# Two accumulation tables for even and odd blocks, and another order of the groups' preparation, in a graph-attention and mixture-of-experts kernel

## The chip, the cores and the metric

The kernel runs as one program on one core of a Trainium2 chip. The metric is the device time of one execution in microseconds (us), as a median over runs. Engines are named as in the profile: PE (matmul) and PEld (its weight load), DVE, ACT, POOL and SP; SPq and ACTq are the DMA issues of SP and ACT.

## The reference

There are 6250 nodes with 256 features and 100000 edges, sorted by their end node. Cut to what matters:

```python
# first layer: graph attention
h_src = layernorm(x) @ W_src                  # 4 heads x 64
p = exp(leaky_relu(a_src[src] + a_dst[dst]) - max over the node)
out = segment_sum(p * h_src[src], dst) / segment_sum(p, dst) + bias
x1 = x + prelu(layernorm(out) * gamma + beta)
# second layer: 8 experts, each row goes to its 2 best
n2 = layernorm(x1); logits = n2 @ Wg + bg + bias
w = softmax(top2(logits))
x_out = x1 + sum over the 2 experts of w * (relu(n2 @ W1[e] + b1[e]) @ W2[e] + b2[e])
```

## The kernel before, in words

The program has three parts. The first (to 124 us of the profiled execution) normalises x and makes the table `h_src_table`. The second, the edge part (124 to 1150 us), walks over 98 pieces of 1024 edges: POOL gathers 8 x 128 rows of the table for each piece (L655) into one of six `msg` buffers, DVE weighs them and selects, PE sums them by node. SP loads `row_b`, the nodes of a piece, two pieces ahead (L613, L626), through its own DMA queue. POOL may go on to piece s+5 when piece s has been used up (`msg_used`, L653).

The third part (1150 us to the end) is the one that changes most. The 49 tiles of 128 nodes are seven groups g of seven tiles. For each group DVE, ACT and PE do the preparation: `scale_sums`, `add_bias`, `row_stats`, `row_root` (a Newton inverse root, 14 small DVE operations in a chain), `first_norm` on ACT, `affine` (gamma, then beta), `negative_part`, `positive_part`, and the addition of x (`add_x`: on DVE for groups 0 and 1, as an accumulating DMA issued by POOL at L1081 for the others). That gives x1, which SP stores in the table `acc_dram` (L1019). PE then transposes each tile (`columns`) and multiplies it by the gate's weights (`gate`); DVE does statistics again, `row_root(g, 1)`, `choose_first`, `choose_second`, `shares` and `places`; PE counts in `ranks`; ACT writes the normalised rows in `second_norm`. `places` ends with the row numbers `slot_i` (L1349), and `block_table` (L1351 to L1400) works out which block of 128 sorted rows belongs to which expert. POOL then scatters the group's rows, two copies of each of seven tiles, so 14 indirect DMAs (L1089), into `x_sorted`, three for each step of the order below, right behind `add_block` of that step.

The experts work on 105 blocks of 128 rows of `x_sorted`: 7 blocks can start after group 0 is placed, 14 more after each of groups 1 to 5, and the last 28 after group 6 (`KBLK`, `BASE` = 0, 7, 21, 35, 49, 63, 77). For block b: SP loads it (`load_block`, L1028, one queue, in order), PE transposes it (`x_columns`), ACT and DVE split it into a high and a low part (`x_high`, `x_low` L1404), PE does `first_layer`, ACT the relu, PE `hidden_columns`, ACT and DVE split again, PE `second_layer` (L1548 to L1555), ACT scales the result into `yb` (`y_out_of_bank`, L1180), and POOL adds it into `acc_dram` with an accumulating indirect DMA (`add_block`, L1100). Each of these adds waits until the one before it has landed (L1099), since two blocks may hold the same node. `yb` has four buffers, so y of block b waits for the add of b-4 (L1179); `xb` has eight, so the load of b waits for the add of b-8 (L1038). When all adds have landed, SP and ACT copy `acc_dram` to the output, DRAM to DRAM, seven pieces each (`copy_out`, L1003).

All engines run through one loop of steps n (`STEPS`), written out when the program is built. Step n works on block n - `BLK0`, and `AT[g]` says at which step each operation of group g stands. Within step n, PE does first_layer(b+2), x_columns(b+3), hidden_columns(b+1), second_layer(b); DVE does x_low(b+3), hidden_low(b+1), and then the groups' operations of that step; SP loads block b+5. So for a group whose first block is B, PE needs that block in step B-3 of the block count, and waits there (in order) if it has not come. `places` stands at blocks 3, 14, 26, 40, 54, 68 for groups 1 to 6, that is nine blocks ahead of B for groups 3 to 6. `fill_pads` (L1021) is done by SP in the step of the last group's `places`: it waits for `table_ready`, then issues eight DMAs before the next block's load.

Of the kernel before, what the change touches and what calls it, by code (L numbers as in the profile page):

```python
# [5 lines left out]
F32 = mybir.dt.float32  # L6
# [43 lines left out]
BLK0 = 31  # L50
AT = [dict(scale=0, bias=1, stats=2, stats_b=3, root=4, norm=5, gamma=6, beta=7, neg=8, pos=9, add=10, columns=11,
           again=12, again_b=13, root2=14, second=15, first_expert=16, second_expert=17, shares=18, places=19),
      dict(scale=5, bias=5, stats=15, stats_b=15, root=20, norm=20, gamma=21, beta=22, neg=23, pos=24, add=25, columns=26,
           again=26, again_b=27, root2=28, second=29, first_expert=31, second_expert=32, shares=33, places=34),
      dict(scale=20, bias=20, stats=29, stats_b=30, root=33, norm=33, gamma=34, beta=34, neg=35, pos=35, add=35, columns=38,
           again=38, again_b=39, root2=39, second=40, first_expert=42, second_expert=43, shares=44, places=45)]
for begin in (36, 50, 64, 78):
    AT.append(dict(scale=begin, bias=begin + 1, stats=begin + 2, stats_b=begin + 3, root=begin + 4, norm=begin + 5, gamma=begin + 7,
                   beta=begin + 8, neg=begin + 9, pos=begin + 10, add=begin + 10, columns=begin + 13, again=begin + 13, again_b=begin + 14,
                   root2=begin + 15, second=begin + 16, first_expert=begin + 18, second_expert=begin + 19, shares=begin + 20,  # L60
                   places=begin + 21))
# [13 lines left out]
def inverse_root(nc, variance, roots, root_i, result):  # L75

    v, half_v, square = roots[:, 0, :], roots[:, 1, :], roots[:, 2, :]
# [18 lines left out]
def build_program(nc, x, src_idx, dst_part, dst_row, W_src, W_dst, att_src, att_dst, bias, ln_gamma, ln_beta,  # L96
# [22 lines left out]
    acc_tiles = acc_dram[0:NP_, :].rearrange("(t p) d -> p t d", p=P)  # L119
    x_sorted = nc.dram_tensor("x_sorted", [NX * REGION + NX * P, XW], F32).ap()  # L120
# [6 lines left out]
    with ExitStack() as whole:  # L127
# [37 lines left out]
        x_first = [nc.alloc_sbuf_tensor_at(f"x_first{g}", [P, TG, D], F32, offset=early_at + (g + 1) * ET * ROW * 4) for g in range(DIRECT)]  # L165
        vec_in, x3_in = sem("vec_in"), [sem(f"x3_in{g}") for g in range(DIRECT)]

        with ExitStack() as edge_ctx:
# [393 lines left out]
            with ExitStack() as c:  # L562
# [46 lines left out]
                def _(sp):  # L609
# [4 lines left out]

                    w2_rows = w2_dram.rearrange("p a e k d -> p a (e k) d")
# [281 lines left out]
        with ExitStack() as c:  # L897
# [11 lines left out]
            xTg = nc.alloc_sbuf_tensor_at("xTg", [P, 2, D], F32, offset=X_at)  # L909
# [13 lines left out]
            roots = sb("roots3", [P, 3, TG], F32, c)  # L923
            root_i = sb("root_i3", [P, TG], I32, c)
# [35 lines left out]
            y_done, y_ready, added, copied = sem("y3_done"), sem("y3_ready"), sem("added"), sem("copied")  # L960
# [6 lines left out]
            def pairs_at(n, stage):  # L967

                return [(g, j) for g in range(GRP) for j in range(TG) if AT[g][stage] + j // 2 == n]

# [26 lines left out]
            def copy_out(engine, half):  # L997

                engine.wait_ge(added, 16 * NBLK)
                for g in range(GRP):  # L1000
                    lo = g * TG * P + half * (TG * P // 2)
                    rows = slice(lo, lo + TG * P // 2)
                    engine.dma_start(out[rows, :].rearrange("(a b) d -> a (b d)", b=4), acc_dram[rows, :].rearrange("(a b) d -> a (b d)", b=4)).then_inc(copied, 16)  # L1003

            @block.sync
            def _(sp):
# [21 lines left out]
                def load_block(b):  # L1028
# [8 lines left out]
                    if b >= XB:  # L1037
                        sp.wait_ge(added, 16 * (b - XB + 1))  # L1038
# [25 lines left out]
            def _(pool):  # L1064
# [555 lines left out]
```

## Time and profile before

| | us |
|---|---|
| median of 3 runs | 1910.17 |
| the runs | 1914.36, 1910.17, 1902.10 |
| the profiled execution, its own time | 1905.33 |
| its span, first to last instruction | 1903.7 |
| from the last add's landing (1880.24) to the end of the span | 23.5 |

All rows below are of that one profiled execution; their first column is in us from the start of its span.

### The profile page before, as it was taken

The numbers are of one execution on the slowest core, as the hardware profiler recorded it, in microseconds if no ns is written. First come the engines' busy times: TensorE is split into PE (matmuls) and PEld (weight loads), VectorE is DVE, ScalarE is ACT, GpSimd is POOL, SyncE is SP. The second block draws the span as 40 slices with busy tenths as digits, with TensorE's granted clock in tenths as the row PEclk, the third lists the DMA queues.
The fourth block names the chain that finished last, engine by engine and source line by source line (L and its number), as shares of the span: only waits on it lengthen the run. The fifth ranks groups of instructions, "written<-read, shape, count | busy, mean of one in ns | idle before, by whom it ended". The sixth has DMA issues, their size and how long they took to land. (4 is left out here: it accounts for less than half of the span.)

```text
span 1903.7 us, 29401 instructions
## 1 busy us (share of the span) xinstructions
PE 1299.7 (68%) x7123; PEld 1035.9 (54%) x7124; DVE 1078.3 (57%) x2381; ACT 383.2 (20%) x1013; POOL 1064.4 (56%) x1024
## 2 busy tenths in 40 slices
PE   0845556666777677778877883347776868679990
PEld 0733445445555556566666663236565757567770
DVE  7665545656566666666776777745554646342220
ACT  0730000000000000000000001234343525244440
POOL 0027777777777777777777750442526263543331
PEclk9977878878887878888898996578888879799995
DMA  6235555555555455554555558424525353543335
GB/s 197 78 109 154 152 142 161 160 151 138 154 161 154 143 150 160 153 155 138 154 162 152 138 150 303 151 70 86 119 54 131 56 115 54 111 81 76 59 54 151
DMA packets 154973, 249.35 MB, mean 131 GB/s; under 512 B 37008, under 2 KB 104465, under 8 KB 153832
## 3 DMA queue, kind: packets, MB, share of 16 engines
q0 software_dynamic: 62016, 135.73, 29.6%
q1 hardware_dynamic: 79474, 84.29, 14.4%
q10 hardware_dynamic: 13334, 27.83, 4.4%
q14 instruction: 114, 0.93, 0.1%
q8 instruction: 35, 0.57, 0.1%
HBM read 193.65 MB, written 61.68 MB: 134 GB/s over the span
## 5 line engine op out<-in xcount | busy, mean ns | idle before, releaser
L655 POOL DMA_INDIRECT msg<-h_src_table,idx x784 | 761.7, 972 | 247.2 <-issue 247.2
L875 PE MATMUL ps_agg<-msg,sel_e 128*128 128x260 f32 x2336 | 646.1, 442 | 73.4 <-DVE sel_e L773 73.4
L875 PEld LDWEIGHTS ps_agg<-msg,sel_e 128*128 128x128 f32 x2336 | 511.4, 223 | 186.6 <-DVE sel_e L773 91.5
L1100 POOL DMA_INDIRECT acc_dram<-yb,xb x105 | 167.9, 1599 | 336.0 <-ACT yb L1180 174.8
L749 DVE TENSOR_TENSOR msg<-msg,ps_w 128x2048 f32<-128x2048 f32 x98 | 223.4, 2280 | 0.3 <-ACT ps_w L665 0.3
L773 DVE SCALAR_TENSOR_TENSOR sel_e<-ps_col,block_base,dst_f 128x1024 f32<-128x1024 f32 x146 | 187.2, 1282 | 35.8 <-issue 35.8
L665 ACT ACTIVATE ps_w<-score 128x32 f32<-128x32 f32 x98 | 19.7, 201 | 905.4 <-DVE score L743 905.4
L1404 DVE TENSOR_TENSOR xTl<-ps_x,xTh 128x256 fp32r<-128x256 f32 x105 | 44.4, 423 | 254.2 <-ACT xTh L1174 254.0
L852 PE MATMUL ps_tab<-node_parts,sel_n 128*128 x1168 | 51.4, 176 | 196.1 <-DVE sel_n L716 189.0
L716 DVE TENSOR_SCALAR sel_n<-row_b,node_id 128x1024 bf16<-128x1024 int16 x146 | 69.5, 500 | 182.1 <-issue 177.3
L1089 POOL DMA_INDIRECT x_sorted<-xn,slot_i x98 | 120.2, 1226 | 71.8 <-DVE slot_i L1349 43.4
L852 PEld LDWEIGHTS ps_tab<-node_parts,sel_n 128*128 128x128 bf16 x1168 | 38.8, 98 | 213.7 <-issue 211.1
L1553 PE MATMUL ps_y<-w2h,hh 128*128 x420 | 132.7, 316 | 0.0
L1555 PE MATMUL ps_y<-w2h,hl 128*128 x420 | 121.6, 290 | 0.0
L1554 PE MATMUL ps_y<-w2l,hh 128*128 x420 | 121.4, 289 | 0.0
L1529 PE MATMUL ps_h<-w1h,xTh 128*128 x210 | 95.0, 453 | 36.8 <-DVE xTl L1404 36.5
L1412 DVE TENSOR_TENSOR hl<-ps_t,hh 128x256 fp32r<-128x256 f32 x210 | 79.2, 419 | 58.7 <-ACT hh L1187 58.7
L1174 ACT CAST xTh<-ps_x 128x256 fp32r<-128x256 f32 x105 | 39.0, 371 | 274.8 <-PE ps_x L1515 274.8
L1530 PE MATMUL ps_h<-w1l,xTh 128*128 x210 | 90.1, 429 | 0.0
L1531 PE MATMUL ps_h<-w1h,xTl 128*128 x210 | 89.9, 428 | 0.0
L1553 PEld LDWEIGHTS ps_y<-w2h,hh 128*128 128x128 f32 x420 | 82.5, 197 | 13.3 <-issue 1.6
L1515 PE MATMUL ps_x<-ident,xb 128*128 128x128 f32 x210 | 44.4, 296 | 60.8 <-DMA xb<-x_sorted 60.6
(196 smaller groups left out, 1754.9 us busy)
## 6 DMA issues: line engine op xcount, KB each, us to landing
row_b<-dst SPq DMA_DIRECT2D x98, 256.0 KB, 3.6
xb<-x_sorted SPq DMA_DIRECT2D x105, 129.0 KB, 2.1
msg<-h_src_table,idx POOLq DMA_INDIRECT x784
h<-in_W ACTq DMA_DIRECT2D x32, 256.0 KB, 3.5
w_dram<-w2s SPq DMA_DIRECT2D x32, 256.0 KB
h_src_table<-hs SPq DMA_DIRECT2D x7, 910.0 KB, 4.2
xs<-in_x SPq DMA_DIRECT2D x7, 896.0 KB, 5.7
acc_dram<-S SPq DMA_DIRECT2D x7, 896.0 KB, 4.1
```

Source lines behind the costliest of these rows:

```text
L655: nc.gpsimd.indirect_dma_start(out=msg[u][:, r, :], out_offset=None, in_=table, in_offset=bass.IndirectOffsetOnAxis(ap=idx[:, u, r:r + 1], ...
L749: nc.vector.tensor_tensor(h4, h4, ps_w[:, u % 2, 0:ET * HEADS].rearrange("p (r h) -> p r h", h=HEADS).unsqueeze(3) .to_broadcast([P, ET, H ...
L773: nc.vector.scalar_tensor_tensor(out=sel_e[:, slot, :, :], in0=ps_col[:, 0:P].unsqueeze(1).to_broadcast([P, ET, P]), scalar=block_base[:, ...
L852: m = nc.tensor.matmul(bank[:, r * W:(r + 1) * W], sel_n[:, u % 2, slot, r * P:(r + 1) * P], node_parts[:, bass.ds(b, 1), :], start=False, ...
L875: m = nc.tensor.matmul(ps_agg[:, slot, 0:ROW], sel_e[:, slot, r, :], msg[u][:, r, :], start=r == 0, stop=r == ET - 1)
L1089: nc.gpsimd.indirect_dma_start(out=x_sorted, out_offset=bass.IndirectOffsetOnAxis(ap=slot_i[:, q, j:j + 1], axis=0), in_=xn2[:, q, j, :], ...
L1100: nc.gpsimd.indirect_dma_start(out=acc_dram, out_offset=bass.IndirectOffsetOnAxis(ap=xb[:, b % XB, D + 1:XW].bitcast(I32), axis=0), in_=yb ...
L1529: nc.tensor.matmul(ps_h[:], high, w1h[:, e, k, :], start=k == 0, stop=False)
L1530: nc.tensor.matmul(ps_h[:], high, w1l[:, e, k, :], start=False, stop=False)
L1553: nc.tensor.matmul(ps_y[:, 0:D], high, w2h[:, e, m, :], start=False, stop=False)
L1554: nc.tensor.matmul(ps_y[:, 0:D], high, w2l[:, e, m, :], start=False, stop=False)
L1555: i = nc.tensor.matmul(ps_y[:, 0:D], low, w2h[:, e, m, :], start=False, stop=m == KH - 1)
```

## The change

Blocks with an odd number are added into a second table `odd_dram`, set to zero by a DMA of SP at the start of the edge part. An add now waits for the add two blocks before it, which went to the same table. At the end, `acc_dram` and `odd_dram` are loaded to SBUF group by group (SP and ACT), DVE adds them, and SP stores the sum to the output.

The order: `BLK0` goes from 31 to 33. `places` stands at step 31 for group 1 (ahead of all blocks; it was in block 3's step), and at blocks 13, 27, 41, 55, 69 for groups 2 to 6, that is eight blocks ahead of the group's first block. The preparation of a group is spread anew: `block_table` is a step later than `places`; `row_root` of a group's second norm is computed in one chain with the next group's first norm; `first_norm` comes four steps after its root (for groups 4 to 6) and not in the same step; `choose_second` is directly one step ahead of `places`; `positive_part` and `add_x` of the next group come five steps behind `places` (they were three behind). The tiles of `columns` and `second_norm` are done in three steps (3, 2, 2 tiles; it was 2, 2, 2, 1), with four `xTg` buffers for two. The number of blocks and the work in each are the same.

```diff
-BLK0 = 31
...
+BLK0 = 33
+AT = [dict(scale=0, bias=1, stats=2, root=4, norm=5, gamma=6, beta=7, neg=8, pos=9, add=10, columns=11, again=12, root2=14,
+           second=15, first_expert=16, second_expert=17, shares=18, places=19, table=19),
+      dict(scale=5, bias=5, stats=15, root=20, norm=20, gamma=21, beta=22, neg=23, pos=24, add=25, columns=26, again=26, root2=28,
+           second=29, first_expert=30, second_expert=30, shares=31, places=31, table=33),
+      dict(scale=20, bias=20, stats=34, root=35, norm=35, gamma=37, beta=37, neg=38, pos=38, add=38, columns=41, again=41, root2=42,
+           second=43, first_expert=44, second_expert=45, shares=46, places=46, table=47)]
+for begin in (48, 62, 76, 90):
+    AT.append(dict(scale=begin - 10, bias=begin - 9, stats=begin - 8, root=begin - 6, norm=begin - 2, gamma=begin, beta=begin + 1,
+                   neg=begin + 2, pos=begin + 3, add=begin + 3, columns=begin + 7, again=begin + 7, root2=begin + 8, second=begin + 9,
+                   first_expert=begin + 10, second_expert=begin + 11, shares=begin + 12, places=begin + 12, table=begin + 13))
+AT[3].update(scale=36, bias=39, stats=40)
+THIRDS = ((0, 1, 2), (3, 4), (5, 6))
...
+                    sp.dma_start(odd_dram.rearrange("(a q) d -> a q d", q=16), x[N:N + 16, :].unsqueeze(0).to_broadcast([(NP_ + P) // 16, 16, D])).then_inc(zero_out, 16)
...
-            def copy_out(engine, half):
...
+            def block_added(engine, b):
+
+                engine.wait_ge(added[b % 2], 16 * (b // 2 + 1))
+
+            def odd_buffer(g):
+
+                return X[:] if g % 3 == 2 else xn2[:, g % 3, :, 0:D]
...
                     if b >= XB:
-                        sp.wait_ge(added, 16 * (b - XB + 1))
+                        block_added(sp, b - XB)
...
-                copy_out(sp, 0)
-                sp.wait_ge(copied, 16 * 2 * GRP)
+                def load_even(g):
+                    if g >= 3:
+                        sp.wait_ge(total_out[g % 3], 16 * (g // 3))
+                    sp.dma_start(S[:, g % 3, :, 0:D], acc_tiles[:, g * TG:(g + 1) * TG, :]).then_inc(even_in[g % 3], 16)
+
+                for b in (NBLK - 2, NBLK - 1):
+                    block_added(sp, b)
+                for g in range(3):
+                    load_even(g)
+                for g in range(GRP):
+                    sp.wait_ge(total_ready, g + 1)
+                    sp.dma_start(out_tiles[:, g * TG:(g + 1) * TG, :], S[:, g % 3, :, 0:D]).then_inc(total_out[g % 3], 16)
+                    if g + 3 < GRP:
+                        load_even(g + 3)
...
                     pool.wait_ge(y_ready, b + 1)
-                    if k == 0:
+                    if k <= 1:
                         x1_stored(pool, g)
-                    if b:
-                        pool.wait_ge(added, 16 * b)
+                    if b == 1:
+                        pool.wait_ge(zero_out, 16)
+                    if b >= 2:
+                        block_added(pool, b - 2)
                     nc.gpsimd.indirect_dma_start(
-                        out=acc_dram, out_offset=bass.IndirectOffsetOnAxis(ap=xb[:, b % XB, D + 1:XW].bitcast(I32), axis=0),
-                        in_=yb[:, b % YB, :], in_offset=None, compute_op=ALU.add).then_inc(added, 16)
+                        out=odd_dram if b % 2 else acc_dram, out_offset=bass.IndirectOffsetOnAxis(ap=xb[:, b % XB, D + 1:XW].bitcast(I32), axis=0),
+                        in_=yb[:, b % YB, :], in_offset=None, compute_op=ALU.add).then_inc(added[b % 2], 16)
...
                     if b >= YB:
-                        act.wait_ge(added, 16 * (b - YB + 1))
+                        block_added(act, b - YB)
...
-                copy_out(act, 1)
+                for b in (NBLK - 2, NBLK - 1):
+                    block_added(act, b)
+                for g in range(GRP):
+                    if g >= 3:
+                        act.wait_ge(total_ready, g - 2)
+                    act.dma_start(odd_buffer(g), odd_tiles[:, g * TG:(g + 1) * TG, :]).then_inc(odd_in[g % 3], 16)
...
                     if at["root2"] == n:
-                        row_root(g, 1)
+                        row_root([(k, 0) for k in groups_at(n, "root")] + [(g, 1)])
...
+                    if at["table"] == n:
                         block_table(g)
...
+                for g in range(GRP):
+                    dve.wait_ge(even_in[g % 3], 16 * (g // 3 + 1))
+                    dve.wait_ge(odd_in[g % 3], 16 * (g // 3 + 1))
+                    total = S[:, g % 3, :, 0:D]
+                    nc.vector.tensor_tensor(total, total, odd_buffer(g), ALU.add).then_inc(total_ready, 1)
...
-                    for g, j in pairs_at(n, "columns"):
+                    for g, j in tiles_at(n, "columns")[0:2]:
                         columns(g, j)
```

## Rows read from the trace of the kernel before

**Rows 1.** Waits of 1735 to 1880 us: engine, line, releaser: us in total, times, longest.

```profile
POOL acc_dram L1100 <- DMA acc_dram<-yb,xb: 70.2, 24, 3.2
```

**Rows 2.** Timeline of ACT near the end: start, duration, then idle before and releaser.

```profile
1791.82 0.47 ACT L1180 ACTIVATE yb<-ps_y,xb 128x256 f32<-128x256 f32 x1 [0.64 <-PE ps_y L1555]
1795.71 0.47 ACT L1180 ACTIVATE yb<-ps_y,xb 128x256 f32<-128x256 f32 x1 [0.65 <-PE ps_y L1555]
...
1862.47 0.47 ACT L1180 ACTIVATE yb<-ps_y,xb 128x256 f32<-128x256 f32 x1 [4.05 <-DMA acc_dram<-yb,xb]
```

**Rows 3.** Timeline of all engines, 1872 to 1904 us.

```profile
1876.48 1.55 POOL L1100 DMA_INDIRECT acc_dram<-yb,xb  x1 [2.94 <-DMA acc_dram<-yb,xb]
1880.24 4.53 SPq L1003 DMA_DIRECT2D out_x<-acc_dram  x7
```

**Rows 4.** Timeline of DVE, 1565 to 1656 us (groups 4 to 5).

```profile
1565.87 0.42 DVE L1404 TENSOR_TENSOR xTl<-ps_x,xTh 128x256 fp32r<-128x256 f32 x1 [16.02 <-ACT xTh L1174]
...
1613.57 0.18 DVE L1349 TENSOR_SCALAR slot_i<-slot_f 128x14 int32<-128x14 f32 x1
...
1617.87 0.15 DVE L1394 TENSOR_SCALAR btab<-col 128x1 int32<-128x1 f32 x1
...
1621.77 2.03 DVE L1279 TENSOR_TENSOR S<-S,vec 128x1792 f32<-128x1792 f32 x1
...
1655.17 0.42 DVE L1404 TENSOR_TENSOR xTl<-ps_x,xTh 128x256 fp32r<-128x256 f32 x1 [16.25 <-ACT xTh L1174]
```

**Rows 5.** Timeline of POOL, 1621 to 1646 us.

```profile
1621.84 2.80 POOL L1089 DMA_INDIRECT x_sorted<-xn,slot_i  x1 [0.31 <-issue]
...
1639.84 1.80 POOL L1081 DMA_DIRECT2D S<-in_x  x1
...
1645.21 0.98 POOL L1089 DMA_INDIRECT x_sorted<-xn,slot_i  x1 [0.30 <-issue]
```

**Rows 6.** The chain that ended last, 1384 to 1391 and 1640 to 1656 us: start, us.

```profile
1384.14 2.45 DMA x_sorted<-xn,slot_i
...
1645.21 5.44 DMA x_sorted<-xn,slot_i
```

**Rows 7.** Timeline of ACT: two steps with two tiles of columns each.

```profile
1576.92 0.47 ACT L1180 ACTIVATE yb<-ps_y,xb 128x256 f32<-128x256 f32 x1
...
1582.12 0.47 ACT L1180 ACTIVATE yb<-ps_y,xb 128x256 f32<-128x256 f32 x1
```

**Rows 8.** Timeline of DVE, 1190 to 1352 us: the slots of groups 0, 1 and 2.

```profile
1190.01 0.22 DVE L1311 TENSOR_TENSOR logit<-ps_g,rstd 128x56 f32<-128x56 f32 x1 [0.70 <-PE ps_g L1495]
...
1196.22 0.17 DVE L1349 TENSOR_SCALAR slot_i<-slot_f 128x14 int32<-128x14 f32 x1
...
1262.34 0.17 DVE L1349 TENSOR_SCALAR slot_i<-slot_f 128x14 int32<-128x14 f32 x1
...
1351.99 0.45 DVE L1349 TENSOR_SCALAR slot_i<-slot_f 128x14 int32<-128x14 f32 x1
```

**Rows 9.** Timeline of PE, 1229 to 1295 us.

```profile
1229.90 1.02 PE L1495 MATMUL ps_g<-wg,xTg 128*128 128x8 f32 x4 [0.46 <-ACT xTg L1158]
...
1288.26 0.69 PE L1515 MATMUL ps_x<-ident,xb 128*128 128x128 f32 x2 [24.02 <-DMA xb<-x_sorted]
...
1294.88 0.38 PE L1515 MATMUL ps_x<-ident,xb 128*128 128x128 f32 x2
```

**Rows 10.** Windows: us, busy us of PE, PEld, DVE, ACT, POOL, PE clock, DMA share, GB/s.

```profile
3.00:30.00 27.00, 0.00 (x0) 0.00 (x0) 18.43 (x64) 0.00 (x0) 1.43 (x8) 1.00 0.99 324
1151.90:1168.00 16.10, 0.00 (x0) 0.00 (x0) 14.13 (x37) 3.55 (x7) 0.87 (x6) 0.58 1.01 321
1172.00:1194.00 22.00, 10.14 (x42) 8.47 (x42) 18.19 (x61) 6.83 (x13) 0.00 (x0) 0.50 1.02 416
```

**Rows 11.** Timeline of DVE, 154 us: the first sum added in the edge part.

```profile
154.28 0.41 DVE L758 TENSOR_TENSOR acc<-acc,ps_agg  x1
```

**Rows 12.** Timeline of POOL, 178 us: the first gather of piece 5.

```profile
178.89 0.94 POOL L655 DMA_INDIRECT msg<-h_src_table,idx  x1 [0.30 <-issue]
```

More of the change, by code:

```diff
@@ L49 @@
 XB, YB = 8, 4
-BLK0 = 31
[L51 to L61, printed above, removed]
+BLK0 = 33
[5 more added lines that the diff above has]
+           second=43, first_expert=44, second_expert=45, shares=46, places=46, table=47)]
@@ L75, in inverse_root @@
 def inverse_root(nc, variance, roots, root_i, result):
-    v, half_v, square = roots[:, 0, :], roots[:, 1, :], roots[:, 2, :]
+    v, half_v, square = (roots[:, k] for k in range(3))
     dve = nc.vector
@@ L965, in groups_at, with tiles_at @@
                 return [g for g in range(GRP) if AT[g][stage] == n]
-            def pairs_at(n, stage):
-                return [(g, j) for g in range(GRP) for j in range(TG) if AT[g][stage] + j // 2 == n]
+            def tiles_at(n, stage):
+                return [(g, j) for g in range(GRP) for k, part in enumerate(THIRDS) for j in part if AT[g][stage] + k == n]
             def block_of(n):
@@ new lines, in row_stats, with row_root @@
+                    for j in range(TG):
+                        nc.vector.bn_aggr(meanvar[:, norm, j, :], stats[:, norm, j, :])
+                def row_root(norms):
+                    dve.drain()
+                    for g, norm in norms:
+                        if norm == 1 and g:
+                            dve.wait_ge(xn2_ready, TG * g)
+                        if norm == 0 and g:
+                            dve.wait_ge(n1_done, TG * g)
+                    which = slice(0, 2) if len(norms) == 2 else slice(norms[0][1], norms[0][1] + 1)
+                    inverse_root(nc, meanvar[:, which, :, 1], roots[:, :, which, :], root_i[:, which, :], rstd[:, which, :])
+                    for g, norm in norms:
+                        less, ready = ((nmr1, n1_ready), (nmr, n2_ready))[norm]
+                        nc.vector.scalar_tensor_tensor(out=less[:], in0=meanvar[:, norm, :, 0], scalar=-1.0, in1=rstd[:, norm, :],
+                                                       op0=ALU.mult, op1=ALU.mult).then_inc(ready, 1)
@@ L1420, in prepare @@
                     if at["stats"] == n:
-                        row_stats(g, 0, 0, 4)
-                    if at["stats_b"] == n:
-                        row_stats(g, 0, 4, TG)
-                    if at["root"] == n:
-                        row_root(g, 0)
+                        row_stats(g, 0)
+                    if at["root"] == n and not any(other["root2"] == n for other in AT):
+                        row_root([(g, 0)])
                     if at["gamma"] == n:
@@ L1560, in _ @@
                         pe.wait_ge(wg_ready, 1)
-                    for g, j in pairs_at(n, "columns"):
+                    for g, j in tiles_at(n, "columns")[0:2]:
                         columns(g, j)
@@ L1581, in _ @@
                         second_layer(b)
-                    for g, j in pairs_at(n, "columns"):
+                    for g, j in tiles_at(n, "columns")[2:]:
+                        columns(g, j)
+                    for g, j in tiles_at(n, "columns"):
                         gate(g, j)
```

55 lines of the change are left out of this document (22 added, 33 removed).

## The prediction

> **What bounds the kernel now.** I read the page's slices first, then the waits of the third part, then the timeline engine by engine, and last the chain that ended last. The reader is to see three regimes.
>
> At the end, POOL's adds are a chain. The waits put 70.2 us in 24 waits on the landing of the add before [rows 1]; one add is 1.55 us of issue plus 2.94 us of wait, so 4.5 us a block [rows 3]. ACT shows what PE could do: while `yb` has room, y follows y in 3.9 us (1791.82, 1795.71) and ACT waits for PE; by 1862.47 it waits 4.05 us for an add to land [rows 2]. The last add lands at 1880.24, and the copy to the output fills the 23.5 us left.
>
> Between the groups, POOL's scatters are the bound. Group 5's slots are known at 1613.57, and DVE gets the first block of that group at 1655.17 after an idle of 16.25 us: a stretch of 41.6 us [rows 4] in which PE runs out of blocks while POOL issues 14 scatters, four adds and the accumulating DMA of x, almost without a wait. The other half of a period is paced by steps: from 1565.87 to the slots at 1613.57 are eight steps, 47.7 us [rows 4]. A period of 14 blocks is thus 89.3 us where PE alone would need 54.
>
> At the front, PE waits 24.0 us for block 7, the first of group 1 [rows 9], since group 1's slots come only at 1262.34 [rows 8], in block 3's step.
>
> **Front.** Now group 1 is chosen and placed before the blocks start. Its gates end at 1230.9 [rows 9]; group 0 took 6.2 us from logits to slots [rows 8], so group 1's slots come at 1237 instead of 1262.3. Its 14 scatters, at 1.3 us each, are out by 1256, and block 7 is in SBUF by 1262. The blocks start 5 us later than before (behind the choice), and their first steps carry `block_table` (4.1 us), statistics, the root with the norm in the same step, and the scaling. A step of DVE is 1.9 us up to the end of hidden_low plus what stands behind it; estimates from these durations are 6.5, 5.1, 8.4 and 4.6 us, so x_low(7) comes at 1273, 16.4 us earlier than in the trace (PE had the block at 1288.3 [rows 9]). From there nine steps to group 2's slots: two with two 2.03 us operations (6.0 each), 4.0, one that waits for x's DMA (7.6), three with columns (5.9, 5.3, 5.3), 4.0 and one that ends in `ranks` (6.3), plus 3.8 us to the slots: 54.2 us; it was 62.6. Group 2's slots: 1327 instead of 1352.0 [rows 8], -24.8 us. Ends: -10 (if POOL or SP is late at block 7) and -36 (every step at its lower end).
>
> **Middle.** The stretch from slots to first block loses x's DMA, which is now five steps behind `places` and comes after the stall: 1.8 us of issue and 0.3 of gap [rows 5]. The last scatter landed after 5.44 us where that DMA was queued ahead of it, and after 2.45 us where it was not [rows 6]: 2.7 us more (3.0 at most). And a scatter costs 0.98 us, but 2.80 us beside a 2.03 us operation of DVE (1621.84 beside 1621.77) [rows 4, 5]; `positive_part` now comes after the stall, so three such meetings are left of four: 1.2 us. 41.6 - 2.1 - 2.7 - 1.2 = 35.6 us; I take 35.4 for groups 2 to 5. For group 6 the eight pads of SP come behind a table that is two us later; I take 40. The added waits cost nothing here: add b waits for b-2, which landed a step ago. The four `xTg` buffers are worth nothing by themselves.
>
> By the Trainium skill (SBUF — State Buffer, "SBUF: two separate sides") the port pair of DVE and GpSimd is an exclusive lock, so a scatter would wait for DVE's operation to end: moved operations would then cost or save the whole meeting. The trace agrees in kind, with 1.8 us at most [rows 5]; a full 2 us for the meeting saved would make the stretches 0.8 us shorter each.
>
> Against this, `places` is now eight blocks ahead of its group and not nine, so nine steps lie between the stall's end and the slots. Their price, from x_low to x_low: 6.4 for the first (PE took 6.6 us from transpose to transpose behind a stall [rows 9]), 4.4, 3.9, 4.0, then columns of three tiles 5.9, two tiles 5.2 (a two-tile step takes 5.2 [rows 7]) and 5.3, then 4.0, and 6.3 for the step in which PE waits for `choose_second` before `ranks` (an estimate: 2.4 us on 3.9). With 3.8 to the slots, longer by `shares`, 49.2 us. The step in which ACT waited for the root costs nothing any more, and `block_table` (4.1 us [rows 4]) is hidden in the scatters' stretch. A period becomes 84.7 us, -4.6. From group 2's slots to y of block 89: 4 x 35.4 + 4 x 49.2 + 40 + 60 (15 blocks at 3.9 and 2 us behind x_low of block 77) = 438.4; it was 1795.71 - 1351.99 = 443.7. That is -5.3, small because the ninth step eats the gain. Ends: +38 (steps and stretches as long as before) and -35 (steps at 3.9 where nothing is named).
>
> **End of the blocks.** From y of block 89, 15 blocks at 3.9 us, less some 2.5 us since the last three have no first layer, then 0.7 us and the landing, 3.76 us [rows 3]: 60 us. It was 1880.24 - 1795.71 = 84.5. Two adds in flight need 4.5 us in 7.8, and POOL 1.9 of 3.9. So -24.5; the ends are -25 and 0 (below).
>
> **The sum of the tables.** The copy took 23.5 us for 6.42 MB. Now 2 x 6.42 MB are loaded and 6.42 MB stored, 19.3 MB, in rows of 1 KB. Such loads ran at 324 GB/s and such stores at 321 [rows 10]: 59 us. Nothing of it can start before the last adds, SP holds the next load until the store of three groups before has landed, and DVE's first and the last add (2 us each) and landings stand outside; some of these rates are means with gaps. I take 64 us, +40.5. Ends: 52 (large pieces ran at 416 GB/s [rows 10], 46 us, plus 6) and 74 (10 us of gaps more).
>
> By the Trainium skill (DMA: Bandwidth & Descriptors, "Where 436 GB/s comes from") HBM to SBUF is bound by some 358 GB/s for a core, and SBUF's side by 436. An estimate by these is 54 and 44 us for the bytes, so 5 or 15 us less than my term; the window at 416 GB/s shows that the first is not a hard limit here.
>
> **Zeroing the odd table.** 6.5 MB, DRAM to DRAM, at the start of the edge part. By the copy's rate (6.42 MB in some 20 us) it takes 20 us of all DMA engines, and `row_b` of pieces 2 and 3 queue behind it on SP. POOL is the bound there, and it has slack: piece 5 may be gathered once piece 0 is summed, at 154.7, and POOL comes to it at 178.9 [rows 11, 12], 24 us later. I take 0; the ends are 0 and +20.
>
> **Sum.** 1903.7 - 24.8 - 5.3 - 24.5 + 40.5 = 1889.6 us of span; the execution's own time is 1.6 more than its span, so 1891. It was 1905.33, and that is 4.8 under the median of the runs, 1910.17. I put 1892 as the time to be measured, since either base could be met. A measurement of this kernel tells about 1% from no change, that is under 1891 or over 1929.
>
> **Rivals.**
> A. The sum above: 0.46, with a range of its own of 1878 to 1908.
> B. The last loads stream at 416 GB/s, so the final pass is 52 to 54 us: 1881. For it: the window of the weights. Against it: those pieces are large, and the windows with 1 KB rows show 321 and 324. 0.14. The figure of 436 in the Trainium skill (DMA: Bandwidth & Descriptors, "Where 436 GB/s comes from") would give much the same.
> C. The adds of both tables run one after the other in POOL's queue in spite of the two semaphores, at 4.5 us each: the tail's 24.5 us are not saved, 1916. Against it: POOL's scatters are issued at 1.3 us and all landed 2.45 us behind the last. 0.10.
> D. The other side: the lead that is one step shorter decides. If steps cost what they did (44.7 us in eight, 5.6 each) and the stretch stays 41.6, a period is 41.6 + 9 x 5.6 + 3.8 = 95.8 us. Against my sum that is 5 us in four spans and 6 in three stretches: 1892 + 38 = 1930, slower than before. It decides as soon as the nine steps average over 5.5 us. For it: PE stands still only in the stretch, and the work of the steps is the same in total. Against it: the 8 us step in which ACT waited for the root is gone, and no columns fall into the slow steps behind a stall. 0.12.
> E. The middle gains 15 us more than I think (steps near 3.9 us): 1876. 0.10.
> F. Zeroing holds the gathers up for its whole 20 us: 1912. 0.08.
>
> **Range and chances.** 1866 to 1920 holds all of A to C and E and F and leaves out most of D and the far ends. Faster by over 1% (under 1891): 0.17 of A, all but little of B and E, so 0.40. Slower (over 1929): half of D and a little else, 0.07. The rest is within 1%: 0.53.
>
> **What would show it.** y every 3.9 us to the last block, and POOL's adds waiting for ACT and not for a landing; group 1's slots near 1237 and no wait for block 7; stretches from slots to first block of 35 us, with stalls of PE still there; slots 85 us apart; a final pass of 64 us from the last landing, with DMA share near 1; POOL's gathers at the same times as before. The prediction is wrong if slots are 95 us apart (D), if adds still follow in 4.5 us (C), if the last pass is under 55 us (B), or if the first adds of the edge part shift POOL (F).

## The result, and the profile after

| | us |
|---|---|
| median before | 1910.16 |
| median after | 1926.12 (four runs, 1923.96 to 1928.51) |
| ratio | 1.0092, interval [1.0067, 1.0117] |
| the profiled execution after: its time, its span | 1924.85, 1923.2 |

The kernel became 0.9% slower, where 1892 us was forecast: 34 us over the likeliest case and 6 over the range.

I went through the terms of the sum in order. The end first, since it is plainest: ACT's timeline of the kernel after, then POOL's (start, duration, instruction, idle before it and releaser).

```profile
1794.55 0.47 ACT L1204 ACTIVATE yb<-ps_y,xb 128x256 f32<-128x256 f32 x1 [0.65 <-PE ps_y L1589]
1798.44 0.47 ACT L1204 ACTIVATE yb<-ps_y,xb 128x256 f32<-128x256 f32 x1 [0.64 <-PE ps_y L1589]
...
1853.76 0.47 ACT L1204 ACTIVATE yb<-ps_y,xb 128x256 f32<-128x256 f32 x1 [2.07 <-PE ps_y L1589]
```

```profile
1851.97 1.56 POOL L1124 DMA_INDIRECT odd_dram<-yb,xb  x1 [1.01 <-ACT yb L1204]
1854.51 1.55 POOL L1124 DMA_INDIRECT acc_dram<-yb,xb  x1 [0.98 <-ACT yb L1204]
```

ACT waits for PE to the last block and no longer for an add, as it did in [rows 2], and POOL's last adds wait for ACT, not for a landing as in [rows 3]. Block 89's y stands at 1798.44, the last add lands at 1858.31: 59.9 us where 60 were forecast.

Then the final pass, in DVE's timeline of the kernel after, with SP's stores of the same stretch:

```profile
1867.61 2.03 DVE L1506 TENSOR_TENSOR S<-S,xn 128x1792 f32<-128x1792 f32 x1 [17.14 <-DMA xn<-odd_dram]
...
1889.41 2.03 DVE L1506 TENSOR_TENSOR S<-S,xn 128x1792 f32<-128x1792 f32 x1 [9.27 <-DMA S<-acc_dram]
1899.62 2.03 DVE L1506 TENSOR_TENSOR S<-S,xn 128x1792 f32<-128x1792 f32 x1 [8.19 <-DMA S<-acc_dram]
...
1915.69 2.03 DVE L1506 TENSOR_TENSOR S<-S,xn 128x1792 f32<-128x1792 f32 x1 [6.03 <-DMA S<-acc_dram]
```

```profile
1858.31 2.04 SPq L1071 DMA_DIRECT2D S<-acc_dram  x3
1869.66 0.38 SPq L1079 DMA_DIRECT2D out_x<-S  x1
1880.71 0.36 SPq L1071 DMA_DIRECT2D S<-acc_dram  x1
```

The pass runs from 1858.3 to 1923.2, 64.9 us where 64 were forecast. From the fourth piece on DVE waits 6 to 9 us for a load each time: the fourth load is issued only at 1880.71, when the store of 1869.66 has landed.

The front came out as well. Group 2's slots stood at 1352.0 in [rows 8] and were forecast at 1327. In DVE's timeline of the kernel after they stand at 1329.41:

```profile
1195.72 0.17 DVE L1380 TENSOR_SCALAR slot_i<-slot_f 128x14 int32<-128x14 f32 x1
1235.90 0.17 DVE L1380 TENSOR_SCALAR slot_i<-slot_f 128x14 int32<-128x14 f32 x1
...
1270.98 0.42 DVE L1436 TENSOR_TENSOR xTl<-ps_x,xTh 128x256 fp32r<-128x256 f32 x1 [1.63 <-ACT xTh L1198]
...
1329.41 0.17 DVE L1380 TENSOR_SCALAR slot_i<-slot_f 128x14 int32<-128x14 f32 x1 [0.43 <-issue]
```

Group 1's slots are at 1235.9 (forecast 1237), and `x_low` of block 7 at 1271.0 (forecast 1273) with no wait for the block.

What remains is the middle. A whole period of the kernel after, again DVE's timeline (`x_low` is L1436, the slots L1380):

```profile
1512.28 0.17 DVE L1380 TENSOR_SCALAR slot_i<-slot_f 128x14 int32<-128x14 f32 x1
...
1546.24 0.42 DVE L1436 TENSOR_TENSOR xTl<-ps_x,xTh 128x256 fp32r<-128x256 f32 x1 [16.59 <-ACT xTh L1198]
...
1551.89 0.42 DVE L1436 TENSOR_TENSOR xTl<-ps_x,xTh 128x256 fp32r<-128x256 f32 x1 [1.30 <-ACT xTh L1198]
...
1556.71 0.42 DVE L1436 TENSOR_TENSOR xTl<-ps_x,xTh 128x256 fp32r<-128x256 f32 x1
...
1567.03 0.42 DVE L1436 TENSOR_TENSOR xTl<-ps_x,xTh 128x256 fp32r<-128x256 f32 x1 [7.12 <-ACT xTh L1198]
...
1604.91 0.17 DVE L1380 TENSOR_SCALAR slot_i<-slot_f 128x14 int32<-128x14 f32 x1
```

The stretch from slots to first block is 34.0 us (41.6 in [rows 4]; forecast 35.4). But from that block to the next slots are 58.7 us, where 49.2 were forecast, and one step of it, 1556.71 to 1567.03, takes 10.3 us. The chain that ended last passes through that step (start, duration):

```profile
1551.31 9.57 DMA S<-in_x
1560.88 0.02 issue
1560.89 0.38 SPq L1027
...
1561.77 4.08 DMA xb<-x_sorted
1565.85 0.04 issue
1565.90 0.69 PE ps_x L1549 x2
```

Line 1027 is SP's store of the group's finished x1 (`store_x1`). It waits for the accumulating DMA of x, 9.57 us after that DMA's issue. SP works in order, so the load of the next block (L1048) is issued only behind the store, at 1561.77, and PE gets the block 4.1 us later. x's DMA itself is late because of where `positive_part` stands, in POOL's timeline of the kernel after:

```profile
1551.31 1.72 POOL L1103 DMA_DIRECT2D S<-in_x  x1 [8.73 <-DVE S L1319]
```

POOL waited 8.7 us for `positive_part` (L1319), which in DVE's order stands behind the `x_low` for which DVE had been standing still. Before, that DMA went out at 1639.84, 15 us ahead of the group's first block [rows 4, 5], and it landed at 1648.4, ahead of the last scatter (1650.7), for which SP and PE had to wait anyway.

The by-line waits of 1190 to 1870 us size it. First the kernel before, then the one after (us in total, times, longest):

```profile
PE ps_x L1515 <- DMA xb<-x_sorted: 60.6, 17, 24.0
```

```profile
PE ps_x L1549 <- DMA xb<-x_sorted: 110.4, 11, 16.3
```

Not all of this rise is the hold. In the kernel before, PE stood another 37.2 us in the stretches for x's DMA (`ps_q`, L1486), which counts under another line; after, that is 4.1 us. The waits for a held block are 4.9, 6.1, 6.9 and 5.8 us, one in each of the four spans behind groups 2 to 5: 23.6 us.

By terms, as differences between measured and forecast: front +2.2 us; the four stretches -5.3; the four spans behind them (57.4, 57.2, 58.7, 57.3 us for 49.2 each) +33.8; group 6's stretch -0.5; from its first block to block 89's y +2.6; the end -0.1; the final pass +0.9. Together +33.6, and 1889.6 + 33.6 = 1923.2, the span.

### The profile page after: what moved, and what is told of

It is laid out like the page before. It is cut to its first block and busy times, and to the rows that moved or that the text cites. A ratio compares the mean times of both kernels' runs of the same rounds, so it can differ in the third digit from the quotient of the medians.

```text
span 1923.2 us, 29317 instructions
## 1 busy us (share of the span) xinstructions
PE 1292.6 (67%) x7123; PEld 1035.1 (54%) x7124; DVE 1084.0 (56%) x2336; ACT 384.2 (20%) x1013; POOL 1055.6 (55%) x1024
## 5 line engine op out<-in xcount | busy, mean ns | idle before, releaser
L1436 DVE TENSOR_TENSOR xTl<-ps_x,xTh 128x256 fp32r<-128x256 f32 x105 | 44.3, 422 | 254.5 <-ACT xTh L1198 253.9
L1111 POOL DMA_INDIRECT x_sorted<-xn,slot_i x98 | 112.8, 1151 | 105.5 <-DVE slot_i L1380 77.8
L1124 POOL DMA_INDIRECT acc_dram<-yb,xb x53 | 84.5, 1594 | 137.0 <-ACT yb L1204 103.3
L1124 POOL DMA_INDIRECT odd_dram<-yb,xb x52 | 87.0, 1673 | 114.6 <-ACT yb L1204 87.9
L1549 PEld LDWEIGHTS ps_x<-ident,xb 128*128 128x128 f32 x210 | 30.4, 152 | 128.9 <-DMA xb<-x_sorted 115.5
L1563 PE MATMUL ps_h<-w1h,xTh 128*128 x210 | 90.4, 431 | 13.5 <-DVE xTl L1436 12.5
```

The source lines that it names most:

```text
L1111: nc.gpsimd.indirect_dma_start(out=x_sorted, out_offset=bass.IndirectOffsetOnAxis(ap=slot_i[:, q, j:j + 1], axis=0), in_=xn2[:, q, j, :], ...
L1124: nc.gpsimd.indirect_dma_start(out=odd_dram if b % 2 else acc_dram, out_offset=bass.IndirectOffsetOnAxis(ap=xb[:, b % XB, D + 1:XW].bitcas ...
L1549: i = nc.tensor.transpose(ps_x[:, k * P:(k + 1) * P], xb[:, b % XB, k * P:(k + 1) * P], ident[:])
L1563: nc.tensor.matmul(ps_h[:], high, w1h[:, e, k, :], start=k == 0, stop=False)
```

## The experiments

Theory 1 is what the chain shows: the middle is lost because SP's `store_x1`, one step behind `add_x`, holds the loads of blocks until x's DMA has landed. The chief rival is D of the prediction, that the nine steps cost this much by their own work. The median of before was 1906.69 us in the runs of the first four, 1911.25 in those of the next four and 1912.25 in those of the last two, so ratios are compared.

**The store four steps later** (the kernel after, one edit).

```diff
-                    for g in groups_at(n - 1, "add"):
+                    for g in groups_at(n - 5, "add"):
```

> The changed kernel, but SP issues the store of x1 (store_x1) five steps behind add_x and not one. Theory 1 (in the changed kernel SP waits in that store for x's accumulating DMA, which now starts only behind PE's stall, and the load of the next block stands behind it): the span from a group's first x_low to the next group's slots falls from 57 us to 49 to 51 us in each of groups 3 to 6, the stretches from slots to first block stay at 34 us, and the time falls by 4 x 7 = 28 us to 1895 (1890 to 1903). Theory 2 (the nine steps cost 57 us by their own work: columns of three tiles, the wait for choose_second, the root): no wait of SP is in it, the spans stay at 57 and the time at 1926.

Measured: 1884.33 us, ratio 0.9863 [0.9828, 0.9899]. One edit in one queue turns the slower kernel into a faster one, and by more than the 28 us expected: 37.2 us between the two spans. The spans behind the first blocks are 47.5, 47.7, 48.2 and 50.4 us, and the stretches stay at 34. The same part of DVE's timeline as above:

```profile
1526.55 0.43 DVE L1436 TENSOR_TENSOR xTl<-ps_x,xTh 128x256 fp32r<-128x256 f32 x1 [16.71 <-ACT xTh L1198]
1531.77 0.42 DVE L1436 TENSOR_TENSOR xTl<-ps_x,xTh 128x256 fp32r<-128x256 f32 x1 [0.88 <-ACT xTh L1198]
1536.59 0.42 DVE L1436 TENSOR_TENSOR xTl<-ps_x,xTh 128x256 fp32r<-128x256 f32 x1
1539.71 0.42 DVE L1436 TENSOR_TENSOR xTl<-ps_x,xTh 128x256 fp32r<-128x256 f32 x1
1544.43 0.39 DVE L1436 TENSOR_TENSOR xTl<-ps_x,xTh 128x256 fp32r<-128x256 f32 x1
```

The 10.3 us step is 3.1 us, and the one behind it 4.7 for 5.9. The second gain has to do with PE's clock, as the windows show (us, then busy us of PE, PEld, DVE, ACT and POOL, the granted clock, DMA share, GB/s), first of the kernel after, then of this one, behind the place of the hold:

```profile
1558.00:1566.00 8.00, 1.14 (x6) 0.62 (x5) 1.91 (x1) 0.11 (x1) 1.77 (x2) 0.84 0.96 220
1566.00:1571.00 5.00, 5.00 (x25) 4.40 (x26) 2.84 (x9) 1.98 (x5) 0.00 (x0) 0.58 0.39 94
```

```profile
1537.00:1545.00 8.00, 8.00 (x51) 6.51 (x51) 7.06 (x22) 3.49 (x9) 3.28 (x3) 1.00 0.79 142
```

Around the held load PE had 1.14 us of work in 8 us and then ran at a granted clock of 0.58, mostly the 1.2 GHz level; without the hold it stays at 1.00 (2.4 GHz). PE's waits for blocks in this version, up to 1830 us:

```profile
PE ps_x L1549 <- DMA xb<-x_sorted: 86.8, 6, 16.4
```

That is 23.6 us under the kernel after, just the four held loads. The four spans gave back 36.8 us, 9.2 each: 5.9 us of waiting, and 3.3 us in steps in which PE did not wait for a block (the step behind the hold is 1.3 us shorter on average). So the hold is paid twice. Rival D is out: the same nine steps with the same work take 48.5 us on average.

**The store one step later**, to see a dose.

```diff
-                    for g in groups_at(n - 1, "add"):
+                    for g in groups_at(n - 2, "add"):
```

> The kernel after with SP's store of a group's last block one step later instead of four. Theory 1 (the loads are held by their place in SP's queue, until x's addition has landed 9.6 us after its issue, which is nearly two steps): one more block is loaded ahead, so about half of what four steps gave in each of the four spans comes back; 4 to 6 us each, 1900 to 1910 in all, with spans from a group's first x_low to the next slots of 52 to 54 us. Rival (the traffic of the two transfers close together slows the loads, whatever the queue): one step's shift changes little, 1918 to 1926.

Measured: 1902.13 us, ratio 0.9953 [0.9931, 0.9975]; spans 51.4, 50.5, 53.3 and 52.0 us. Between 57.7 (no step) and 48.5 (four), as the place in the queue would have it: one more block had been loaded ahead. In the group shown above the wait moves to the next block, `x_low` to `x_low` now being 3.1, 7.3 and 7.2 us. The rival of this run (the two transfers' traffic as such) would have left the time near that of the kernel after. It has a part, which the traces size: the block's load right behind the store lands in 4.0 to 4.2 us in the kernel after and in 4.1 to 4.7 in this one, where the median of all block loads of the kernel after is 2.2. So some 2 us of each wait are the load's own slower transfer beside the store, and the rest is its late issue.

**`add_x` two steps earlier**, the other way out.

```diff
-                   neg=begin + 2, pos=begin + 3, add=begin + 3,
+                   neg=begin + 1, pos=begin + 1, add=begin + 1,
```

> The changed kernel with negative_part, positive_part and add_x of groups 3 to 6 two steps earlier, three steps behind places as in the kernel before. Theory 1: x's DMA lands before PE's stall ends, so SP's store holds no load and the spans fall from 57 to 50 us (-28), but POOL issues that DMA within the scatters again and the last scatters land behind it: stretches of 39 to 40 us instead of 34 in groups 2 to 5 (+20 to +22): 1926 - 28 + 21 = 1919 (1913 to 1925). Theory 2: spans stay at 57, stretches grow: 1947.

Measured: 1912.49 us, ratio 1.0021 [1.0002, 1.0041]. The spans that end in the slots of groups 3 to 6 fall to 47.5 to 50.1 us, but the stretches of groups 2 to 5 go back up from 34 us to between 38.2 and 39.2, since x's DMA and the long DVE operations are among the scatters again. Either place of `add_x` costs something; moving the store is the one that costs nothing.

**The two halves of the change apart.** First the changed order with one table and the copy out as before:

```diff
-                        out=odd_dram if b % 2 else acc_dram,
+                        out=acc_dram,
...
-                        block_added(pool, b - 2)
+                        block_added(pool, b - 1)
```

> The changed kernel's order of the groups' operations, with the one table, the wait of each add for the one before it, and the copy to the output of the kernel before. If the two parts of the change are independent: against the changed kernel the final pass falls from 64.9 to 23.5 us (-41.4), the adds of the last 15 blocks cost 24.5 us again, and the zeroing's 0.5 us goes: 1926 - 17 = 1909 (1905 to 1913), the same as before the change; spans of 57 us and stretches of 34 us stay as in the changed kernel (theory 1 and 2 alike). If the second table also shortens the middle, the slots of group 6 come later than 1696 us.

Measured: 1908.56 us, ratio 1.0004 [0.9984, 1.0023]. Stretches of groups 2 to 5 34.3 to 34.7 us, spans 57.3 to 58.4: both effects of the order, the good and the bad, are here without the tables, and with the front and group 6 they come to nothing. Then the old order with two tables:

```diff
-BLK0 = 33
+BLK0 = 31
...
(AT as in the kernel before, everything of the tables as in the kernel after)
```

> The kernel before with the two tables, the zeroing and the final pass alone, in the old order. If the parts are independent: final pass +41.4, end of the blocks -24.5, zeroing +0.5, so 1910 + 17 = 1927 (1923 to 1932), with the slots of group 6 at 1698 us as before. If adds were what held the middle, slots come earlier and the time is under 1920.

Measured: 1919.18 us, ratio 1.0059 [1.004, 1.0079]. That is 8 us under the expected time, and some 6 us by the ratio, as the kernel before was faster in these runs too. The end and the pass are as forecast (56.1 us from block 89's y to the last add, against 80.8 before), but block 89's y comes at 1789.2 for 1795.7, though the order is that of before. So the tables seem to shorten the middle as well, which the prediction did not have. But how much of the 6.5 us is theirs is not shown: 1.9 us of it stand already at group 0's slots (1194.3 for 1196.2), before any block is added, and 3.1 us are one step, behind group 5's first block, that took 5.2 us at a granted clock of 1.00 here and 8.3 us at 0.59 before.

**One table with the late store.** If the tables pay only at the end (24.5 us) and cost 40.5 in the pass, leaving them out of the best version must win.

```diff
 (the changed order with one table)
-                    for g in groups_at(n - 1, "add"):
+                    for g in groups_at(n - 5, "add"):
```

> The changed order with one table and the copy out on the way (as e2_one_table), and SP's store of a group's last block four steps later (as e1_store_late). Theory 1 (the store's place is what cost the middle, and the final pass costs its own length less the tail it spares): the late store gave 41.4 us with two tables; from the 1908.6 of one table in the changed order that gives about 1867 (1862 to 1872), with the spans from a group's first x_low to the next group's slots near 48. Rival (the two tables shorten the middle by themselves, as 6.5 us did in the old order, and the gain needs them): 1872 to 1880.

Measured: 1883.62 us, ratio 0.9842 [0.9807, 0.9876], as with two tables; neither my number nor the rival's range held it. Up to y of block 89 this kernel needs 1779.1 us, the one with two tables 1761.2. The stretches show why: 40.6, 39.9 and 39.6 us for groups 3 to 5, where two tables gave 34. POOL's timeline, first with one table, then with two, at the start of group 3's scatters:

```profile
1408.01 1.55 POOL L1106 DMA_INDIRECT acc_dram<-yb,xb  x1 [2.96 <-DMA acc_dram<-yb,xb]
1414.55 1.55 POOL L1106 DMA_INDIRECT acc_dram<-yb,xb  x1 [4.99 <-ACT yb L1186]
1415.54 0.79 POOL L1081 COPY xn<-tok 128x14 int32<-128x14 int32 x1
1417.16 1.00 POOL L1095 DMA_INDIRECT x_sorted<-xn,slot_i  x1 [0.83 <-POOL xn L1081]
```

```profile
1404.15 1.55 POOL L1124 DMA_INDIRECT acc_dram<-yb,xb  x1 [3.45 <-ACT yb L1204]
1405.12 0.81 POOL L1097 COPY xn<-tok 128x14 int32<-128x14 int32 x1
1410.75 1.00 POOL L1111 DMA_INDIRECT x_sorted<-xn,slot_i  x1 [4.83 <-DVE slot_i L1380]
```

In both, the slots are known at 1410.3 to 1410.9. With two tables POOL already waits for them. With one, the adds in POOL's queue ahead of the scatters are still behind, and the first scatter goes out 6.4 us later. With the early store this lag was hidden: there, with one table, POOL waited 5 to 6 us for the slots of groups 3 to 5, so one table cost nothing in the stretches. That the held steps gave the adds the time to catch up fits this. So with the store moved the tables give 17.9 us in the middle and 24.3 at the end (from block 89's y to the last add, 80.4 against 56.1 us), and cost 41.0 in the last pass (64.9 against 23.9): 1.2 us in sum, as the two spans say (1886.0 and 1887.1). These are single executions; the next version but one shows that the middle's share varies.

**The kernel before with the late store.**

```diff
 (the kernel before)
-                    for g in groups_at(n - 1, "add"):
+                    for g in groups_at(n - 4, "add"):
```

> The kernel before with SP's store of a group's last block four steps later and nothing else. Theory 1 (the store cost time only where positive_part stands behind the wait for the group's first x_low, which it doesn't in the old order): within 0.3% of before. Rival (a late store frees the loads in any order): 10 to 30 us faster than before.

Measured: 1896.24 us, ratio 0.9917 [0.9894, 0.9941]. My expectation was wrong; the rival's direction and size hold. Part of it is direct: with the store ahead of it, the load of group 5's first block is issued 1.1 us behind the last scatter's landing and takes 2.5 us; with the store moved, 0.5 and 2.2. The three stretches ahead of groups 3 to 5 are 0.7 to 1.0 us shorter. More of it lies in the steps behind: in the old order the step behind a group's first block takes 7.2, 9.2 and 8.3 us for groups 3 to 5, and with the store moved 5.2, 5.4 and 5.6. In the kernel before, with its windows, and then in this one:

```profile
1655.17 0.42 DVE L1404 TENSOR_TENSOR xTl<-ps_x,xTh 128x256 fp32r<-128x256 f32 x1 [16.25 <-ACT xTh L1174]
1663.45 0.42 DVE L1404 TENSOR_TENSOR xTl<-ps_x,xTh 128x256 fp32r<-128x256 f32 x1 [4.97 <-ACT xTh L1174]
```

```profile
1659.00:1663.00 4.00, 4.00 (x15) 3.31 (x15) 0.00 (x0) 0.00 (x0) 1.55 (x1) 0.51 0.41 70
```

```profile
1648.10 0.42 DVE L1404 TENSOR_TENSOR xTl<-ps_x,xTh 128x256 fp32r<-128x256 f32 x1 [15.25 <-ACT xTh L1174]
1653.67 0.42 DVE L1404 TENSOR_TENSOR xTl<-ps_x,xTh 128x256 fp32r<-128x256 f32 x1 [2.26 <-ACT xTh L1174]
```

```profile
1652.00:1655.00 3.00, 3.00 (x22) 2.49 (x21) 0.70 (x2) 1.61 (x5) 1.20 (x1) 1.00 0.35 68
```

PE does the same matmuls in that step, at a granted clock of 0.51 before and 1.00 with the store moved. Ahead of it PE had stood idle for 2.17 us waiting for the first block in the kernel before and for 1.14 in this one. That the shorter idle time kept the clock up fits these rows, but no run varied it alone, and others don't fit: group 4's first step in the kernel before took 9.2 us at 0.55 behind a wait of 1.54 us, and with two tables in the old order, with the store in its old place, the three steps took 8.3, 6.7 and 5.2 us behind waits of 2.63, 2.80 and 1.68. So the steps are 8.5 us shorter here in sum, but that the store made all of this is not shown.

**The pads three steps later**, on top of the one-table version. In it DVE's first `x_low` after group 6's slots came 20.5 us behind the one at the slots, with the eight pad DMAs ahead of the block's load on SP.

```diff
-                    for g in groups_at(n, "places"):
+                    for g in groups_at(n - 3, "places"):
```

> e5_one_late, with the pads of the places filled three steps later on SP's queue. Theory: the loads of the three blocks around a group's places no longer stand behind the pads, so 3 to 6 us less than e5_one_late. Rival: the scatters of the last group then end later by the same and the time is the same within 0.2%.

Measured: 1880.86 us, ratio 0.9839 [0.9802, 0.9876], which can't be told from the version without the edit. That step does shrink from 20.5 to 5.6 us, and group 6's stretch from 40.8 to 34.7, but part of it is given back in the next wait (20.3 us of DVE ahead of the first block, for 9.1).

This version is also a second execution of one table with the late store, with the same code up to group 6's places. Its stretches of groups 3 to 5 are 35.6, 36.6 and 39.7 us, and its first scatters go out 1.3, 3.1 and 5.3 us behind the slots; in the version without the edit they were 6.3, 5.4 and 4.1 us behind. With two tables it is 0.45 us in every one of them. So the lag comes with the one table, but its size varies from run to run. Up to y of block 89 this version needs 1770.6 us and the last one below, with two tables and the same late store and pads, 1755.0: 15.6 us, where the first pair gave 17.9.

**All loads of the last pass up front** (the two-table version with the late store, and buffers for all fourteen pieces in the room of the weights).

```diff
-                    if g >= 3:
-                        sp.wait_ge(total_out[g % 3], 16 * (g // 3))
-                    sp.dma_start(S[:, g % 3, :, 0:D], acc_tiles[:, g * TG:(g + 1) * TG, :]).then_inc(even_in[g % 3], 16)
+                    sp.dma_start(even_all[:, g * TG:(g + 1) * TG, :], acc_tiles[:, g * TG:(g + 1) * TG, :]).then_inc(even_in[g], 16)
```

> e1_store_late with the final sum's fourteen loads all issued ahead of its stores, into buffers of their own. Theory (the final pass is bound by bytes at the rate that pieces with rows of 1 KB reach, 321 to 324 GB/s by the windows of before): 19.3 MB take 60 us in place of 64.9, so about 1880. Rival (the pass waits for buffers, and could reach the 416 GB/s of the weights' copy): 47 to 52 us, so about 1869.

Measured: 1879.61 us, ratio 0.982 [0.9783, 0.9856]. The pass takes 56.9 us (1820.8 to 1877.7) for 64.9: between theory and rival. Two windows of the pass (columns as above):

```profile
1834.00:1844.00 10.00, 0.00 (x0) 0.00 (x0) 4.05 (x2) 0.00 (x0) 0.00 (x0) 0.50 1.10 348
...
1866.00:1876.00 10.00, 0.00 (x0) 0.00 (x0) 0.00 (x0) 0.00 (x0) 0.00 (x0) 0.50 1.08 383
```

The first lies among the loads, the second among the last stores. With the queues full the loads run at 348 GB/s and the stores at 383, at a DMA share over 1. The 324 and 321 of [rows 10] are means over gaps: the kernel before loaded at 344 GB/s from 20 to 30 us and stored at 341 from 1153 to 1168 us. In the kernel after the final pass moved 367 and 363 GB/s in the 10 us from 1870 and from 1880, but 257 and 227 in those from 1890 and 1900. So bytes bound the widened pass, at a rate that the theory took too low; the 8 us saved are the gaps in which the loads had waited for stores.

**Both** (the version above, and the pads three steps later).

```diff
-                    for g in groups_at(n, "places"):
+                    for g in groups_at(n - 3, "places"):
```

> Two tables, the changed order, the store of a group's last block four steps later, the final sum's loads all ahead of its stores, and the pads of the places filled three steps later: e8_wide_sum and e7_one_late_pads in one. Theory (both edits keep their gain: the last group's stretch goes from 39.6 us to about 34.5, as e7_one_late_pads showed in its own last stretch): about 5 us less than e8_wide_sum, 1874. Rival (the pads only move the wait to the scatters or to the next blocks): the time of e8_wide_sum within 2 us.

Measured: 1869.99 us, ratio 0.9775 [0.973, 0.982], the fastest version of the study: 2.2% under the kernel before and 3.1% under the kernel after (0.9775 over 1.0092). Group 6's stretch is 31.6 us for 39.6, and y of block 89 comes 5.9 us earlier than in the version above it (1755.0 for 1760.9). But the intervals of the two overlap, so the times alone don't tell them apart.

## Why the prediction was wrong

- **Front, slots of group 2 at 1327:** right in sum; 1329.4. Two misses cancel in part: `x_low` of block 7 came 2 us early, and the way from it to the slots took 58.4 us, not 54.2, with 11.8 us for the step that waits for x's DMA, put at 7.6. The zeroing, taken at 0, too: the first slots of group 0 moved from 1196.2 to 1195.7.
- **Stretches of 35.4 us, 40 for group 6:** right; 34.1 on average and 39.5. They got shorter by what was named, but the meetings of scatters with DVE were mis-sized: the 14 scatters of a stretch took 16.4 to 16.6 us in sum for 18.5 to 18.7 (groups 3 to 5), 2.1 us less, where 1.2 was put down. In the kernel before and the one after, 27 scatters start 0.07 us or more into one of DVE's 2.03 us operations with two inputs, and all end 0.83 to 0.86 us after that operation does, however much of it was left; one that started with the operation took its 0.97 us. With the lock of the Trainium skill (SBUF — State Buffer, "SBUF: two separate sides") the term would have been 34.6 (an estimate). The trace agrees with the lock, and the 1.8 us of [rows 5] do as well: that scatter started 0.07 us into DVE's operation and waited it out.
- **Nine steps, 49.2 us:** this is the step that failed. They took 57.7 us, and four of them make up the whole miss. As the price of the steps' own work it was right: with the store out of the way they took 48.5. The working listed every operation of DVE, PE and ACT and the first load behind a stall, and left out SP's store, which moved along with `add_x`. I had costed moving x's DMA behind the stall as a gain of the stretch, 2.1 + 2.7 us, and didn't ask who waits for it to land: SP, in order, with the block loads behind it. The numbers for it stood in the trace: the DMA lands some 9 us after issue (1639.84 to 1648.4 in the kernel before), and a block's load was issued only some two blocks ahead. A hold of 9.6 us beside steps of 4 to 5 us reaches over two steps.
- **The step forecast at 6.4 us behind a stall:** its row came from group 1's stall [rows 9]. In groups 3 to 5 of the kernel before that step took 7.2 to 9.2 us, and 5.2 to 5.6 with the store moved; in the kernel after it took 5.7 us on average. It goes with PE's granted clock (0.55 to 0.72 over those three steps of the kernel before, 1.00 with the store moved). What sets it there stays open, since 5.2 us at 1.00 occurred with the store in its old place too.
- **The end of the blocks, 60 us, and the final pass, 64 us:** right; 59.9 and 64.9. Rivals B and C are out by the same rows.
- **The tables' worth:** they were given the end only. In the middle they are worth 17.9 and 15.6 us in two pairs of the new order with the late store, since they let POOL come to the scatters in time. In the old order it is at most 6.5 us, by another way: POOL's first scatters went out at most 0.8 us later there with one table. In the kernel after itself the gain was hidden: with one table and the early store y of block 89 came only 0.5 us later.
- **Rival D** had the right sign and nearly the right time (1930), but by a mechanism that isn't there: it wanted stretches of 41.6 and slots 95.8 us apart. Stretches were 34, and slots 92. Its condition, nine steps over 5.5 us on average, was met, by a wait and not by work. It had 0.12.

One of the meetings named above, in the kernel after: DVE's operation ends at 1618.43, the scatter that started within it at 1619.28.

```profile
1616.40 2.03 DVE L1310 TENSOR_TENSOR S<-S,vec 128x1792 f32<-128x1792 f32 x1
```

```profile
1617.76 1.52 POOL L1111 DMA_INDIRECT x_sorted<-xn,slot_i  x1 [0.30 <-issue]
```

A rule of the Trainium skill bears on why the store must wait at all. By DMA: Bandwidth & Descriptors, "Rules for kernel authors", an accumulating DMA reads its destination and writes it back later with nothing to hold the bytes in between, and any other access of these bytes is to wait for its semaphore. The wait could therefore only be moved, not dropped; the chain of the kernel after has it at 9.57 us. The same page ("Where 436 GB/s comes from") puts the HBM side at some 358 GB/s for a core; the widened pass loaded at 348 and moved 339 over all (19.3 MB in 56.9 us), so as a mean that figure was nearer to what the pass can do than the 416 of the weights' window [rows 10], on which rival B rested. It is no hard limit here: the last stores ran at 383 and parts of the pass of the kernel after at 363 and 367.

## What to carry to other kernels

When an operation is moved, follow its completion, not only its issue: look for every in-order queue in which something waits for it, and list what stands behind that waiter. Put a store that nobody needs soon as far back as its buffer allows, never directly behind the slow transfer that it waits for, above all on the queue that feeds the bound engine. And price two edits together as well as apart: here the lag of the adds was hidden by the held loads, so each cure looked worthless or free until the other was in.

## What was not expected of the hardware

- A PE stall can cost more than its length: after 8 us with 1.14 us of work the next 5 us ran at a granted clock of 0.58. In the kernel before, 4 us of a step ran at 0.51 that ran at 1.00 in the version with a wait of 1.14 us ahead of it instead of 2.17; but a wait of 1.54 us went with 0.55 and one of 1.68 with 1.00, so the length of this wait alone does not tell which it will be.
- A scatter issued by POOL (0.98 us alone) that starts within a 2.03 us operation of DVE with two inputs ends 0.83 to 0.86 us behind that operation's end (27 cases), so it costs up to 1.8 us more.
- x's accumulating DMA of 896 KB needs 8.4 to 9.6 us from issue to landing in the kernel after, while the plain store of the same size, for the same five groups, lands in 4.5 to 4.7.
- Pieces with rows of 1 KB, queued without gaps, were loaded at 348 GB/s in the widened pass, as in the gap-free parts of the kernel before (344), and stored at 383, for 341 there. Why the stores were faster was not tried.
